# First u tile made, turned and split inside the dense products, last u tile's sum kept on chip, in a graph-convolution and expert-FFN kernel

## The chip, the cores and the metric

One Trainium2 (trn2) chip, one core. The time is device microseconds of one execution. The median of 3 runs of the kernel before is 1846.38 us (1842.35 to 1847.08).

## What is computed

One layer of a relational graph convolution with a gate, then a mixture of experts. Sizes: N = 1250 rows, D = 1024, R = 8 relations, 20000 edges (`src`, `dst`, `edge_type_8`).

```python
x0 = x                                     # [1250, 1024] f32
xl = layernorm(x0)
# relational graph convolution
u = xl @ root + bias
for r in range(8):
    u += segment_mean(xl[src] where type == r, by dst) @ weight[r]
# gate; w_gate is [2048, 1024]: its upper half meets u, its lower half meets xl
z = concatenate([u, xl], axis=1) @ w_gate + b_gate
x1 = x0 + tanh(u) * z + xl * (1 - z)
# router and experts on layernorm(x1)
logits = layernorm(x1) @ router_w + router_b      # 9 columns, top 2 of softmax
out = x1 + sum of gated expert outputs (gelu FFN, 1024 -> 512 -> 1024, 8 experts)
```

## The kernel before

The 1250 rows make T = 10 tiles of 128. D is KT = 8 blocks of 128, and every output is made in two halves of H = 512 columns. All products are exact to float32 by a split: each operand is a high and a low part, and three matmuls (low x high, high x low, high x high) stand for one. ScalarE makes a high part by a copy, VectorE the low part by a subtraction.

**Dense stage** (the block from L223). The normed rows are turned once and kept on chip, split, as xT_hi and xT_lo. Then come UNITS = 10 weight matrices (8 relations, the root, the half of the gate that meets xl), two halves each, ten tiles each: SLOTS = 200 slots. In a slot TensorE runs `product` (24 dense matmuls, L752 to L754) into one of four banks of `ps_y`. ScalarE copies the bank to `y_out` (L497, semaphore `s_ysb`), and SP stores it to `y_scratch` in DRAM (`store_tile`, L274). SP also loads the next weights in four parts (`load_w`, L258); ScalarE makes `w_hi` (L491), VectorE `w_lo` (L558).

**Gathers in the same slots.** From slot 103 and again from slot 163 a slot also carries a piece of the sums over edges. GpSimd gathers rows of `y_scratch` by edge into `msg` (L420). ScalarE scales and copies them to `part_hi` (L515), VectorE makes the low part and the selection matrix (L698, L700), and TensorE adds them into `ps_u` behind the slot's product (`gather_up`, L794 and L797). There are 2T = 20 such sums: k = 0 to 9 for relations 0 to 4, k = 10 to 19 for the rest. `take_part(k)` on VectorE (L715 for k >= 10) takes a sum out. For k < 10 the bias is added and the result is stored in `u_scratch`; for k >= 10 the stored first part is loaded again into the single buffer `u_sb` (`load_part`, L289), added, and stored (`store_part`, L284). With the shares of 4 and 3 slots, k = 17, 18 and 19 end in slots 193, 196 and 199. The block ends when SP has seen all stores land.

**Gate stage** (the block from L869). Per tile: SP loads the u row block (L882), the root product (L885), the gate product of xl (L890) and x (L892). `make_u` on VectorE adds u and root (L994). TensorE turns u by eight transposes into `ps_tu` (`turn_u`, L1077). ScalarE (L941, `high_u`) and VectorE (L998, `low_u`) split it into uT_hi and uT_lo. `gate(t)` on TensorE starts each half with one matmul of three rows that adds `b_gate` (L1105) and follows with 24 dense matmuls (L1110 to L1112). Among those of the first half stand the transposes of tile t + 1. The last quarter of the gate weights' second half is split here too (`last_high` L957, `last_low` L1003). The b_gate rows are split by `rows_hi` (L962, ScalarE) and `rows_z` (L1055, VectorE, semaphore `g_rlo`). Then ScalarE and VectorE make tanh, norms, x1 and its norm.

ScalarE's order at the stage's start is `last_high` x4, `rows_hi`, `high_u(0)`, `tanh(0)`, `norm(0)`, `high_u(1)`, `copy_z(0, 0)`. VectorE's is constants, `last_low` x2, `make_u(0)`, `last_low` x2, `make_u(1)`, `rows_z`, `low_u(0)`, `make_u(2)`, `difference(0)`, `low_u(1)`. Each engine runs its queue in order, and all orders are written out by hand.

The **expert stage** follows and is not touched.

Of the kernel before, what the change touches and what calls it, by code (L numbers as in the profile page):

```python
# [17 lines left out]
def build_program(nc, x, src, dst, typ, w_all, bias, b_gate, router_w, router_b, w1, w2, out):  # L18
# [10 lines left out]
    P = 128  # L29
    N, D = x.shape  # L30
# [42 lines left out]
    with ctx:  # L73
# [33 lines left out]
        w_lo = [sb(weights, f"w_lo{i}", [P, KT, H], F32R) for i in range(2)]  # L107
        s_w = [sem(f"w_loaded{i}") for i in range(4)]
        s_whi, s_wlo = sem("w_hi_made"), sem("w_lo_made")

        with ExitStack() as ph:
            xT_hi = sb(ph, "xT_hi", [P, KT, NP], F32R)
            xT_lo = sb(ph, "xT_lo", [P, KT, NP], F32R)
# [8 lines left out]
            with ExitStack() as early:  # L122
# [4 lines left out]
                edge_i = sb(early, "edge_i", [EP, 3, EC], I32)  # L127
                tile_i = sb(early, "tile_i", [EP, EC], I32)
                edge_f = sb(early, "edge_f", [EP, 7, EC], F32)
                ohT_all = sb(early, "ohT", [P, 2, T, EC], BF16)  # L130
                slot_i = sb(early, "slot_i", [EP, EC], I32)
                rec = sb(early, "rec", [EP, EC, 4], I32)
# [4 lines left out]
                cnt = sb(early, "cnt", [TR, 2, P], F32)  # L137
                rec_buf = sb(early, "rec_buf", [EP, 2, SC, 4], I32)
                scat_idx = sb(early, "scat_idx", [P, 2, SC], I32)
            ohT = ohT_all[0:EP, :, :, :]  # L140
# [12 lines left out]
            bias_sb = sb(ph, "bias_sb", [P, D], F32)  # L153
# [3 lines left out]
            idx_late = sb(ph, "idx_late", [P, 4], I32)  # L157
            win_late = sb(ph, "win_late", [P, 4], F32)
# [43 lines left out]
            q_bias = sem("bias_loaded")  # L202

            assert NPIECE == 2 * T
            y_view = y_dram.rearrange("(u t p) (h n) -> u t p h n", t=T, p=P, h=2)
# [17 lines left out]
            with nc.Block() as block:  # L223
# [22 lines left out]
                def _(sp):  # L246
# [232 lines left out]
                def _(act):  # L479
                    def xT_high(t):  # L480
                        act.wait_ge(s_xT, t + 1)
                        nc.scalar.activation(xT_hi[:, :, t * P:(t + 1) * P],
                                             ps_t.rearrange("p b (k c) -> p (b k) c", c=P), ACT.Copy).then_inc(s_xhi, 1)
# [51 lines left out]
                    for u in range(GA, UNITS):  # L535
                        for half in range(2):
                            for t in range(T):
# [5 lines left out]
                                if s + 1 in at:  # L543
                                    slot(act, at[s + 1], kept, scale)

                @block.vector
                def _(dve):
# [13 lines left out]
                    def xT_low(t):  # L561
                        dve.wait_ge(s_xhi, t + 1)
                        nc.vector.tensor_tensor(xT_lo[:, :, t * P:(t + 1) * P],
                                                ps_t.rearrange("p b (k c) -> p (b k) c", c=P),
                                                xT_hi[:, :, t * P:(t + 1) * P].bitcast(F32), ALU.subtract).then_inc(s_xlo, 1)
# [137 lines left out]
                    def take_part(k):  # L703
# [17 lines left out]
                    for s in range(2 * GA * T, SLOTS):  # L721
# [7 lines left out]
                        if s + 1 in at:  # L729
                            slot(dve, at[s + 1], kept, select)  # L730
                    take_part(2 * T - 1)

                @block.tensor
                def _(pe):
# [12 lines left out]
                    def product(n, half, t, first=False):  # L747
                        if not (first and t < 4):
                            pe.wait_ge(s_ysb, n * T + t - 3)
                        for k in range(KT):  # L750
                            hi, lo = xT_hi[:, k, t * P:(t + 1) * P], xT_lo[:, k, t * P:(t + 1) * P]
# [69 lines left out]
                    with pe.Fori(2, GA) as u:  # L821
                        for half in range(2):
                            multiply(u * 2 + half, half)
                    for n in range(2 * GA, 2 * UNITS):
                        multiply(n, n % 2, lambda t: gather_up(at[n * T + t]) if n * T + t in at else None)


        with ExitStack() as ph:
# [7 lines left out]
            uT_hi = sb(ph, "uT_hi", [P, 2, D], F32R)  # L836
            uT_lo = sb(ph, "uT_lo", [P, 2, D], F32R)
# [23 lines left out]
            g_u, g_ut, g_uhi, g_ulo = sem("u_made"), sem("u_transposed"), sem("uT_hi_made"), sem("uT_lo_made")  # L861
# [5 lines left out]
            g_n2t, g_n2c, g_log = sem("xn2_transposed"), sem("xn2T_copied"), sem("logits_made")  # L867

            with nc.Block() as block:  # L869
                @block.sync  # L870
                def _(sp):
# [6 lines left out]
                    def load_u(t):  # L878
# [3 lines left out]
                        sp.dma_start(u_sb[:, t % 4, :], u_t[t, :, :]).then_inc(g_ul[t % 4], 16)  # L882
# [11 lines left out]
                    load_u(0)  # L894
                    load_u(1)
# [3 lines left out]
                    sp.dma_start(rows[2:3, 0:NX1], router_b).then_inc(g_par[0], 16)  # L899
                    sp.dma_start(rw[:, :, :], router_w.rearrange("(k p) e -> p k e", p=P)).then_inc(g_par[1], 16)  # L900
# [19 lines left out]
                def _(act):  # L920
                    def tanh(t):
# [3 lines left out]
                        nc.scalar.activation(tanh_u[:, t % 2, :], u_sb[:, t % 4, :], ACT.Tanh).then_inc(g_tanh, 1)  # L925
# [37 lines left out]
                    high_u(0)  # L963
# [18 lines left out]
                def _(dve):  # L982
# [8 lines left out]
                    def make_u(t):  # L991
                        dve.wait_ge(g_ul[t % 4], 16 * (t // 4 + 1))
                        dve.wait_ge(g_yr[t % 2], 16 * (t // 2 + 1))
# [694 lines left out]
```

## Time and profile before

| | us |
|---|---|
| median of 3 runs (lowest, highest) | 1846.38 (1842.35, 1847.08) |
| the profiled execution's own time | 1844.24 |
| its span, first to last instruction | 1842.2 |
| TensorE matmuls busy | 1753.7 (95%) |
| VectorE busy | 803.7 (44%) |
| ScalarE busy | 611.5 (33%) |
| GpSimd busy | 736.8 (40%) |
| mean granted TensorE clock | 0.974 of full |

Times in the rows count from the span's start. PE is TensorE's matmuls, PEld its weight loads, DVE VectorE, ACT ScalarE, POOL GpSimd, SPq SyncE's DMA queue. In brackets stands how long the engine was idle before, and behind `<-` what ended that. A matmul's duration overlaps the next one's, so in a dense stretch the distance of two starts is its price. The dense stage ends near 1311 to 1320, the gate stage near 1507.

### The profile page before, as it was taken

The numbers are of one execution on the slowest core, as the hardware profiler recorded it, in microseconds if no ns is written. First come the engines' busy times: TensorE is split into PE (matmuls) and PEld (weight loads), VectorE is DVE, ScalarE is ACT, GpSimd is POOL, SyncE is SP. The second block draws the span as 40 slices with busy tenths as digits, with TensorE's granted clock in tenths as the row PEclk, the third lists the DMA queues.
The fourth block names the chain that finished last, engine by engine and source line by source line (L and its number), as shares of the span: only waits on it lengthen the run. The fifth ranks groups of instructions, "written<-read, shape, count | busy, mean of one in ns | idle before, by whom it ended". The sixth has DMA issues, their size and how long they took to land. (4 is left out here: it accounts for less than half of the span.)

```text
span 1842.2 us, 26701 instructions
## 1 busy us (share of the span) xinstructions
PE 1753.7 (95%) x8018; PEld 1432.0 (78%) x8019; DVE 803.7 (44%) x1236; ACT 611.5 (33%) x712; POOL 736.8 (40%) x841
## 2 busy tenths in 40 slices
PE   6999999999999999999999999999599967999996
PEld 5888888888888788887888888887477756888885
DVE  8863421011111244444454445545566665536441
ACT  2311111111111333443444344444433325435431
POOL 0007777776776556555533233334000000223221
PEclk9999999999999999999999999999799976999998
DMA  6323332333221567656666567677645438868753
GB/s 209 112 97 88 93 94 64 83 93 113 97 91 46 187 207 229 204 186 198 203 222 223 195 226 251 230 260 235 244 165 196 158 147 302 231 169 255 210 140 69
DMA packets 127678, 314.13 MB, mean 171 GB/s; under 512 B 22957, under 2 KB 23332, under 8 KB 127580
## 3 DMA queue, kind: packets, MB, share of 16 engines
q1 hardware_dynamic: 81820, 187.24, 29.1%
q0 software_dynamic: 42912, 117.91, 22.9%
q10 hardware_dynamic: 2848, 7.74, 1.1%
q8 instruction: 54, 0.88, 0.2%
q14 instruction: 44, 0.36, 0.1%
HBM read 221.80 MB, written 90.84 MB: 170 GB/s over the span
## 5 line engine op out<-in xcount | busy, mean ns | idle before, releaser
L752 PE MATMUL ps_y<-w_hi,xT_lo 128*128 128x512 f32 x1600 | 629.0, 393 | 8.1 <-DVE w_lo L558 2.5
L754 PE MATMUL ps_y<-w_hi,xT_hi 128*128 128x512 f32 x1600 | 625.2, 391 | 0.0
L753 PE MATMUL ps_y<-w_lo,xT_hi 128*128 128x512 f32 x1600 | 624.3, 390 | 0.0
L497 ACT ACTIVATE y_out<-ps_y 128x512 f32<-128x512 f32 x200 | 119.5, 598 | 780.4 <-PE ps_y L754 771.4
L698 DVE SCALAR_TENSOR_TENSOR msg<-msg,winv,part_hi 128x1024 f32 x176 | 225.5, 1281 | 349.9 <-ACT part_hi L515 349.9
L752 PEld LDWEIGHTS ps_y<-w_hi,xT_lo 128*128 128x128 f32 x1600 | 301.0, 188 | 78.2 <-issue 11.1
L754 PEld LDWEIGHTS ps_y<-w_hi,xT_hi 128*128 128x128 f32 x1600 | 301.0, 188 | 63.8
L753 PEld LDWEIGHTS ps_y<-w_lo,xT_hi 128*128 128x128 f32 x1600 | 301.2, 188 | 62.5
L420 POOL DMA_INDIRECT msg<-y_scratch,row_idx x176 | 185.6, 1054 | 335.3 <-PE ps_u L797 283.0
L558 DVE TENSOR_TENSOR w_lo<-w_stage,w_hi 128x1024 fp32r<-128x1024 f32 x84 | 99.4, 1218 | 325.9 <-ACT w_hi L491 325.9
L515 ACT ACTIVATE part_hi<-msg,winv 128x1024 fp32r x176 | 193.6, 1145 | 109.0 <-PE ps_u L797 63.4
L353 POOL DMA_INDIRECT slot_scratch<-rec_buf,scat_idx x160 | 202.6, 1266 | 62.9 <-issue 50.9
L382 POOL DMA_INDIRECT win_buf<-winv_scratch,idx_buf x104 | 108.8, 1046 | 46.0 <-issue 23.8
L794 PE MATMUL ps_u<-part_hi,sel 128*128 128x512 f32 x352 | 111.3, 397 | 1.9 <-DVE sel L700 1.6
L797 PE MATMUL ps_u<-msg,sel 128*128 x352 | 109.8, 393 | 0.0
L404 POOL DMA_INDIRECT win_late<-winv_scratch,idx_late x72 | 79.4, 1102 | 32.1 <-issue 16.5
L491 ACT ACTIVATE w_hi<-w_stage 128x1024 fp32r<-128x1024 f32 x84 | 84.9, 1050 | 0.5 <-ACT y_out L497 0.5
L1236 POOL IOTA tok_id<- 128x10 f32 x1 | 0.2, 160 | 208.9 <-POOLq L869 208.9
L794 PEld LDWEIGHTS ps_u<-part_hi,sel 128*128 128x128 f32 x352 | 65.3, 188 | 19.7 <-DVE sel L700 5.3
L797 PEld LDWEIGHTS ps_u<-msg,sel 128*128 128x128 f32 x352 | 66.1, 188 | 15.7
L1415 DVE TENSOR_TENSOR w_lo<-e_stage,w_hi 128x1024 fp32r<-128x1024 f32 x64 | 75.2, 1219 | 5.0 <-ACT w_hi L1328 5.0
L1110 PE MATMUL ps_z<-w_hi,uT_lo 128*128 128x512 f32 x160 | 76.8, 480 | 0.0
(262 smaller groups left out, 1970.5 us busy)
## 6 DMA issues: line engine op xcount, KB each, us to landing
y_scratch<-y_out SPq DMA_DIRECT2D x190, 256.0 KB, 2.1
w_stage<-w_all SPq DMA_DIRECT2D x88, 512.0 KB, 5.0
e_stage<-w SPq DMA_DIRECT2D x64, 512.0 KB, 5.4
u_scratch<-u_sb SPq DMA_DIRECT2D x20, 512.0 KB, 2.9
u_sb<-u_scratch SPq DMA_DIRECT2D x10, 512.0 KB, 5.0
u_rows<-u_scratch SPq DMA_DIRECT2D x10, 512.0 KB, 4.7
y_root<-y_scratch SPq DMA_DIRECT2D x10, 512.0 KB, 5.5
y_gate<-y_scratch SPq DMA_DIRECT2D x10, 512.0 KB, 4.6
```

What stands on the lines that cost most here:

```text
L353: pool.indirect_dma_start(slot_dram, bass.IndirectOffsetOnAxis(scat_idx[0:EP, b, c:c + 1], 0), rec_buf[:, b, c, :], None, bounds_check=CH ...
L382: pool.indirect_dma_start(win_buf[:, b, c:c + 1], None, winv_dram, bass.IndirectOffsetOnAxis(idx_buf[:, b, c:c + 1], 0), bounds_check=TR * ...
L420: pool.indirect_dma_start(msg[:, j, :].bitcast(F32), None, y_dram[0:units * NP, :], bass.IndirectOffsetOnAxis(row_idx[:, h, j % 2:j % 2 + ...
L497: nc.scalar.activation(y_out[:, t % 2, :], ps_y[:, (half * T + t) % 4, :], ACT.Copy).then_inc(s_ysb, 1)
L515: nc.scalar.activation(part_hi[:, j, :], msg[:, ds((i % 2) * 2 + j, 1), :].bitcast(F32).rearrange("p a n -> p (a n)"), ACT.Copy, scale=win ...
L558: nc.vector.tensor_tensor(w_lo[half][:, 2 * q:2 * q + 2, :], w_stage[:, q, :, :], w_hi[half][:, 2 * q:2 * q + 2, :].bitcast(F32), ALU.subt ...
L698: nc.vector.scalar_tensor_tensor(m, m.bitcast(F32), winv[:, ds(g, 1)], part_hi[:, j, :].bitcast(F32), ALU.mult, ALU.subtract)
L752: nc.tensor.matmul(ps_y[:, (half * T + t) % 4, :], lo, w_hi[half][:, k, :], start=(k == 0), stop=False)
L753: nc.tensor.matmul(ps_y[:, (half * T + t) % 4, :], hi, w_lo[half][:, k, :], start=False, stop=False)
L754: i = nc.tensor.matmul(ps_y[:, (half * T + t) % 4, :], hi, w_hi[half][:, k, :], start=False, stop=(k == KT - 1))
L794: nc.tensor.matmul(ps_u[:, k % 2, h, :], sel[j][:, :], part_hi[:, j, h * H:(h + 1) * H], start=False, stop=False, skip_group_check=True)
L797: m = nc.tensor.matmul(ps_u[:, k % 2, h, :], sel[j][:, :], low[:, h * H:(h + 1) * H], start=False, stop=False, skip_group_check=True)
```

## The change

- The first u tile is finished inside the dense stage. In slot 190 SP loads the stored u tile 0 into a new buffer `u_first`, and the root product of tile 0 into `bias_sb`. In slot 193 VectorE adds them. In slot 198, behind that slot's gather matmuls, TensorE turns the result by eight transposes into two banks of `ps_y`. ScalarE copies it to uT_hi (slot 198), and VectorE makes uT_lo behind its last selections.
- The last u tile stays on chip. In slot 194 SP loads its first part into `u_last`; `take_part(19)` adds into `u_last`; the last `store_part` and the wait for it are gone, and so is the tile's load in the gate stage.
- Memory for this: uT_hi and uT_lo move out of the gate stage and hold tiles 0 and 1 of xT until then. `bias_sb` is `u_last`. Small arrays of the sort and the late gathers are views into `u_last` and `u_first`.
- The gate stage: no load, sum, transposes or split for tile 0. SP issues the three rows first, then the loads of tile 1. The row matmul is the last of each half instead of the first, and only it waits for `g_rlo`. The transposes of tile 1 stand in the second half of `gate(0)`, two behind each of k = 1 to 4. VectorE's start is `last_low` x4, `rows_z`, `make_u(1)`, `difference(0)`, `low_u(1)`, `make_u(2)`. ScalarE's `copy_z(0, 0)` is ahead of `high_u(1)`. TensorE's wait for `g_par[1]` is at tile 3.

```diff
@@ SP, dense stage
+                                if s == SLOTS - T:
+                                    sp.wait_ge(q_ust, 16 * (T + 1))
+                                    sp.dma_start(u_first[:, :], u_view[0, :, :]).then_inc(q_first, 16)
+                                    sp.wait_ge(q_ue, T)
+                                    sp.wait_ge(s_yst[0], 16 * ((2 * ROOT + 1) * (T // 2) + 1))
+                                    sp.dma_start(bias_sb[:, :], y_dram[ROOT * NP:ROOT * NP + P, :]).then_inc(q_first, 16)
                                 k = end_of.get(at.get(s - 3))
-                                if k is not None and T <= k < 2 * T - 1:
+                                if k is not None and T <= k < 2 * T - 2:
                                     load_part(k - T + 1)
-                    store_part(2 * T - 1)
-                    sp.wait_ge(q_ust, 16 * 2 * T)
+                                if s == SLOTS - T + 4:
+                                    sp.wait_ge(g_u, 1)
+                                    sp.dma_start(u_last[:, :], u_view[T - 1, :, :]).then_inc(q_last, 16)
+                    sp.wait_ge(q_ust, 16 * (2 * T - 1))
@@ ScalarE, dense stage
+                                if s == SLOTS - 2:
+                                    act.wait_ge(g_ut, 1)
+                                    nc.scalar.activation(uT_hi[:, 0, :], ps_y[:, 0:2, :].rearrange("p a n -> p (a n)"),
+                                                         ACT.Copy).then_inc(g_uhi, 1)
@@ VectorE, dense stage
+                        elif k == 2 * T - 1:
+                            dve.wait_ge(q_last, 16)
+                            nc.vector.tensor_tensor(u_last[:, :], summed, u_last[:, :], ALU.add).then_inc(q_ue, 1)
...
+                        if s == SLOTS - T + 3:
+                            dve.wait_ge(q_first, 32)
+                            nc.vector.tensor_tensor(u_first[:, :], u_first[:, :], bias_sb[:, :], ALU.add).then_inc(g_u, 1)
+                    dve.wait_ge(g_uhi, 1)
+                    nc.vector.tensor_tensor(uT_lo[:, 0, :], ps_y[:, 0:2, :].rearrange("p a n -> p (a n)"),
+                                            uT_hi[:, 0, :].bitcast(F32), ALU.subtract).then_inc(g_ulo, 1)
                     take_part(2 * T - 1)
@@ TensorE, dense stage
+                    def turn_first():
+                        pe.wait_ge(g_u, 1)
+                        pe.wait_ge(s_ysb, SLOTS - 2)
+                        for k in range(KT):
+                            i = nc.tensor.transpose(ps_y[:, k // 4, (k % 4) * P:(k % 4 + 1) * P], u_first[:, k * P:(k + 1) * P], ident[:, :])
+                        i.then_inc(g_ut, 1)
...
+                            if n * T + t == SLOTS - 2:
+                                turn_first()
@@ gate stage, SP
-                    load_u(0)
-                    load_u(1)
                     sp.wait_ge(g_cst, 1)
                     sp.dma_start(rows[0:1, :], b_gate).then_inc(g_par[0], 16)
                     sp.dma_start(rows[1:2, :], b_gate).then_inc(g_par[0], 16)
                     sp.dma_start(rows[2:3, 0:NX1], router_b).then_inc(g_par[0], 16)
+                    load_u(1)
@@ gate stage, ScalarE
-                    high_u(0)
...
+                        if t == 0:
+                            copy_z(t, 0)
                         if t + 1 < T:
                             high_u(t + 1)
-                        copy_z(t, 0)
+                        if t >= 1:
+                            copy_z(t, 0)
@@ gate stage, VectorE
-                    last_low(0)
-                    last_low(1)
-                    make_u(0)
-                    last_low(2)
-                    last_low(3)
-                    make_u(1)
+                    for q in range(4):
+                        last_low(q)
                     dve.wait_ge(g_rhi, 1)
                     nc.vector.scalar_tensor_tensor(rows_z[:, :], rows_hi[:, :].bitcast(F32), minus[:, :], rows[:, :], ALU.mult, ALU.add).then_inc(g_rlo, 1)
-                    low_u(0)
-                    make_u(2)
+                    make_u(1)
                     difference(0)
                     low_u(1)
+                    make_u(2)
@@ gate stage, TensorE, in gate(t)
-                            nc.tensor.matmul(ps_z[:, h, :], pick_z[:, :], rows_z[:, w], start=True, stop=False)
...
                                 if k == KT - 1:
-                                    m.then_inc(g_z, 1)
-                                if h == 0 and t + 1 < T:
+                                    if t == 0 and h == 0:
+                                        pe.wait_ge(g_rlo, 1)
+                                    nc.tensor.matmul(ps_z[:, h, :], pick_z[:, :], rows_z[:, w], start=False, stop=True).then_inc(g_z, 1)
+                                if t == 0 and h == 1 and 1 <= k <= 4:
+                                    turn_u(1, 2 * k - 2)
+                                    turn_u(1, 2 * k - 1)
+                                if h == 0 and 1 <= t < T - 1:
                                     turn_u(t + 1, k)
@@ gate stage, TensorE, start
-                    each(turn_u, 0)
-                    pe.wait_ge(g_cst, 6)
-                    pe.wait_ge(g_rlo, 1)
-                    pe.wait_ge(g_par[1], 16)
                     for t in range(T):
+                        if t == 3:
+                            pe.wait_ge(g_par[1], 16)
                         gate(t)
```

## Rows read from the trace of the kernel before

**Rows 1.** The page's forty slices: granted clock of TensorE, tenths of full speed
```profile
PEclk9999999999999999999999999999799976999998
```

**Rows 2.** Lists of waits, TensorE and SP's queue: total us, times, longest
```profile
PE ps_tu L1077 <- DVE u_rows L994: 15.5, 1, 15.5
...
PE ps_z L1105 <- DVE uT_lo L998: 3.9, 1, 3.9
...
SPq L223 <- DMA u_scratch<-u_sb: 2.2, 1, 2.2
```

**Rows 3.** Timeline, end of the dense stage: start, duration, engine, line, output<-input [idle before]
```profile
1309.55 0.34 SPq L274 DMA_DIRECT2D y_scratch<-y_out  x1
...
1310.11 0.63 PE L797 MATMUL ps_u<-msg,sel 128*128 x2
1310.40 0.51 SPq L289 DMA_DIRECT2D u_sb<-u_scratch  x1
1315.65 1.22 DVE L715 TENSOR_TENSOR u_sb<-ps_u,u_sb 128x1024 f32<-128x1024 f32 x1 [8.57 <-DMA u_sb<-u_scratch]
1316.90 0.32 SPq L284 DMA_DIRECT2D u_scratch<-u_sb  x1
1319.92 0.32 SPq L882 DMA_DIRECT2D u_rows<-u_scratch  x1
```

**Rows 4.** Timeline, start of the gate stage and its tile 0
```profile
1319.94 3.90 ACT L957 ACTIVATE w_hi<-w_stage 128x1024 fp32r<-128x1024 f32 x4 [10.42 <-PEq L223]
...
1321.95 2.34 DVE L1003 TENSOR_TENSOR w_lo<-w_stage,w_hi 128x1024 fp32r<-128x1024 f32 x2
...
1324.26 0.60 SPq L892 DMA_DIRECT2D xr<-x  x1
...
1327.90 1.06 ACT L962 ACTIVATE rows_hi<-rows 3x1024 fp32r<-3x1024 f32 x1 [4.07 <-DMA rows<-router_b]
...
1329.63 1.27 DVE L1055 SCALAR_TENSOR_TENSOR rows_z<-rows_hi,minus,rows 3x1024 fp32r<-3x1024 f32 x1
...
1332.17 0.76 PE L1105 MATMUL ps_z<-rows_z,pick_z 3*128 3x512 f32 x1 [3.92 <-DVE uT_lo L998]
...
1341.59 0.49 PE L1105 MATMUL ps_z<-rows_z,pick_z 3*128 3x512 f32 x1
1341.70 1.03 ACT L941 ACTIVATE uT_hi<-ps_tu 128x1024 fp32r<-128x1024 f32 x1 [7.72 <-PE ps_tu L1077]
...
1342.01 0.50 PE L1110 MATMUL ps_z<-w_hi,uT_lo 128*128 128x512 f32 x1
...
1342.76 1.23 DVE L998 TENSOR_TENSOR uT_lo<-ps_tu,uT_hi 128x1024 fp32r<-128x1024 f32 x1 [6.30 <-ACT uT_hi L941]
...
1347.67 0.50 PE L1105 MATMUL ps_z<-rows_z,pick_z 3*128 3x512 f32 x1
```

**Rows 5.** Windows, TensorE: stretch, its length, PE busy (matmuls), granted clock, DMA share, GB/s
```profile
1313.00:1314.00 1.00, 0.00 (x0) 0.71 1.02 383
...
1337.00:1338.00 1.00, 1.00 (x6) 0.84 1.03 401
```

**Rows 6.** Timeline, expert stage: eight transposes in a row at full clock
```profile
1593.01 1.03 PE L1599 MATMUL ps_x<-ident,xg 128*128 128x128 f32 x8
```

**Rows 7.** DMA issues: KB each, median us to landing; first two 1235 to 1345
```profile
y_scratch<-y_out SPq DMA_DIRECT2D x11, 256.0 KB, 2.2
...
xr<-x SPq DMA_DIRECT2D x2, 512.0 KB, 7.2
...
xr<-x SPq DMA_DIRECT2D x9, 512.0 KB, 5.4
```

**Rows 8.** Timeline, ScalarE in slot 194: scaling of two gathered messages
```profile
1274.07 2.31 ACT L515 ACTIVATE part_hi<-msg,winv 128x1024 fp32r x2 [1.56 <-POOLq L446]
```

**Rows 9.** Timeline, gate stage: load of xr of tile 2, its use
```profile
1353.03 0.79 SPq L892 DMA_DIRECT2D xr<-x  x1
...
1362.40 1.23 ACT L931 ACTIVATE xnr<-xr,affine,stats 128x1024 f32<-128x1024 f32 x1
```

More of the change, by code:

```diff
@@ L107, in build_program @@
         w_lo = [sb(weights, f"w_lo{i}", [P, KT, H], F32R) for i in range(2)]
+        uT_hi = sb(weights, "uT_hi", [P, 2, D], F32R)
+        uT_lo = sb(weights, "uT_lo", [P, 2, D], F32R)
+        u_first = sb(weights, "u_first", [P, D], F32)
+        u_last = sb(weights, "u_last", [P, D], F32)
+        bias_sb = u_last
         s_w = [sem(f"w_loaded{i}") for i in range(4)]
         s_whi, s_wlo = sem("w_hi_made"), sem("w_lo_made")
+        g_u, g_ut, g_uhi, g_ulo = sem("u_made"), sem("u_transposed"), sem("uT_hi_made"), sem("uT_lo_made")
         with ExitStack() as ph:
-            xT_hi = sb(ph, "xT_hi", [P, KT, NP], F32R)
-            xT_lo = sb(ph, "xT_lo", [P, KT, NP], F32R)
+            xT_hi = sb(ph, "xT_hi", [P, T - 2, D], F32R)
+            xT_lo = sb(ph, "xT_lo", [P, T - 2, D], F32R)
             y_out = sb(ph, "y_out", [P, 2, H], F32)
@@ L136, in build_program @@
                 pre_i = sb(early, "pre_i", [P, 24], I32)
-                cnt = sb(early, "cnt", [TR, 2, P], F32)
                 rec_buf = sb(early, "rec_buf", [EP, 2, SC, 4], I32)
                 scat_idx = sb(early, "scat_idx", [P, 2, SC], I32)
+            rec = u_last[0:EP, 0:4 * EC].bitcast(I32).rearrange("p (c w) -> p c w", w=4)
+            cnt = u_last[0:TR, 4 * EC:4 * EC + 2 * P].rearrange("k (a c) -> k a c", a=2)
+            lent = u_first[0:EP, 0:5 * EC].bitcast(I32).rearrange("p (a c) -> p a c", c=EC)
+            edge_i, tile_i, slot_i = lent[:, 0:3, :], lent[:, 3, :], lent[:, 4, :]
             ohT = ohT_all[0:EP, :, :, :]
@@ L156, in build_program @@
             win_buf = sb(ph, "win_buf", [P, 2, 4], F32)
-            idx_late = sb(ph, "idx_late", [P, 4], I32)
-            win_late = sb(ph, "win_late", [P, 4], F32)
+            idx_late = u_first[:, D - 8:D - 4].bitcast(I32)
+            win_late = u_first[:, D - 4:D]
             s_x = [sem(f"x_loaded{i}") for i in range(2)]
@@ L202, in build_program, with xT @@
             q_bias = sem("bias_loaded")
+            q_first, q_last = sem("first_u_and_root_loaded"), sem("last_part_loaded")
             assert NPIECE == 2 * T
+            def xT(hi, t):
+                if t < 2:
+                    return (uT_hi if hi else uT_lo)[:, t, :]
+                return (xT_hi if hi else xT_lo)[:, t - 2, :]
             y_view = y_dram.rearrange("(u t p) (h n) -> u t p h n", t=T, p=P, h=2)
@@ L835, in build_program @@
             z_sb = sb(ph, "z_sb", [P, D], F32)
-            uT_hi = sb(ph, "uT_hi", [P, 2, D], F32R)
-            uT_lo = sb(ph, "uT_lo", [P, 2, D], F32R)
             x1 = sb(ph, "x1", [P, 2, D], F32)
@@ L867, in build_program, with u_row @@
             g_n2t, g_n2c, g_log = sem("xn2_transposed"), sem("xn2T_copied"), sem("logits_made")
+            def u_row(t):
+                if t in (0, T - 1):
+                    return (u_last if t else u_first)[:, :]
+                return u_sb[:, t % 4, :]
             with nc.Block() as block:
@@ L881, in load_u @@
                             sp.wait_ge(g_ut, t - 3)
-                        sp.dma_start(u_sb[:, t % 4, :], u_t[t, :, :]).then_inc(g_ul[t % 4], 16)
+                        if t < T - 1:
+                            sp.dma_start(u_sb[:, t % 4, :], u_t[t, :, :]).then_inc(g_ul[t % 4], 16)
                         if t >= 2:
@@ L991, in make_u @@
                     def make_u(t):
-                        dve.wait_ge(g_ul[t % 4], 16 * (t // 4 + 1))
-                        dve.wait_ge(g_yr[t % 2], 16 * (t // 2 + 1))
-                        nc.vector.tensor_tensor(u_sb[:, t % 4, :], u_sb[:, t % 4, :], y_root[:, t % 2, :], ALU.add).then_inc(g_u, 1)
+                        if t < T - 1:
+                            dve.wait_ge(g_ul[t % 4], 16 * ((t + 3) // 4))
+                        dve.wait_ge(g_yr[t % 2], 16 * ((t + 1) // 2))
+                        nc.vector.tensor_tensor(u_row(t), u_row(t), y_root[:, t % 2, :], ALU.add).then_inc(g_u, 1)
                     def low_u(t):
@@ L1076, in turn_u @@
                                 pe.wait_ge(g_ulo, t)
-                        m = nc.tensor.transpose(ps_tu[:, k // 4, (k % 4) * P:(k % 4 + 1) * P], u_sb[:, t % 4, k * P:(k + 1) * P], ident[:, :])
+                        m = nc.tensor.transpose(ps_tu[:, k // 4, (k % 4) * P:(k % 4 + 1) * P], u_row(t)[:, k * P:(k + 1) * P], ident[:, :])
                         if k == KT - 1:
@@ L1109, in gate @@
                                 c = slice(k * P, (k + 1) * P)
-                                nc.tensor.matmul(ps_z[:, h, :], uT_lo[:, t % 2, c], w_hi[h][:, k, :], start=False, stop=False)
+                                nc.tensor.matmul(ps_z[:, h, :], uT_lo[:, t % 2, c], w_hi[h][:, k, :], start=(k == 0), stop=False)
                                 nc.tensor.matmul(ps_z[:, h, :], uT_hi[:, t % 2, c], w_lo[h][:, k, :], start=False, stop=False)
-                                m = nc.tensor.matmul(ps_z[:, h, :], uT_hi[:, t % 2, c], w_hi[h][:, k, :], start=False, stop=(k == KT - 1))
+                                nc.tensor.matmul(ps_z[:, h, :], uT_hi[:, t % 2, c], w_hi[h][:, k, :], start=False, stop=False)
                                 if k == KT - 1:
-                                    m.then_inc(g_z, 1)
-                                if h == 0 and t + 1 < T:
+                                    if t == 0 and h == 0:
[5 more added lines that the diff above has]
+                                if h == 0 and 1 <= t < T - 1:
                                     turn_u(t + 1, k)
```

23 lines of the change are left out of this document (9 added, 14 removed).

## The prediction

> **What bounds the kernel now.** I read first the page's forty slices: the granted clock dips in few of them [rows 1], and TensorE is busy for 95% of the span by the table above. So time can be won only where TensorE stands idle or runs at the lower clock. The list of its waits puts the largest of the whole run at the transposes of u tile 0, 15.5 us, and 3.9 us more at the first gate product, right behind it [rows 2]. The timeline explains both. The last matmuls end at 1310.74 (1310.11 + 0.63). Then the last u part makes a trip: load issued 1310.40, added 1315.65, stored 1316.90, and the stage closes only when the store has landed; SP's first issue of the gate stage stands at 1319.92 [rows 3]. Call that instant B. Behind B tile 0 of u is loaded again, added, turned and split, and the first gate matmul starts at 1332.17 [rows 4]. The clock windows show the third part of the price: full clock until about 1313.4 (a mean of 0.71 in that microsecond), half of it until about 1337.3 [rows 5]. So the first 5.1 us of the gate products run at 1.2 GHz instead of 2.4. The other engines matter here only as links of this chain.
>
> **The close of the dense stage.** Removed: the load of the last part behind its last gather (it is on chip from slot 194 on), its store, and the wait for the store. Left are three ends. (1) The last y store: issued 1309.55, landed 2.2 us later, at 1311.8. (2) TensorE's end at 1310.74. (3) One VectorE add of 1.22 us behind that. In front of all three are now eight transposes in slot 198. Eight of them at full clock take 1.03 us in the expert stage [rows 6]; in a dense stream a little of that overlaps, and a stop at a new semaphore may add 0.2: between 0.8 and 1.3, I take 1.0, as the row has it. TensorE then ends at 1311.75, the y store at 1312.8, the add at about 1313.2 (with 0.2 for the signal). From the landed store to the first operation of the next stage it took 0.5 us: SP waited 2.2 us for it [rows 2], 1316.90 + 0.32 + 2.2 = 1319.4, and issued at 1319.92. So B = 1313.7: **6.2 us less**. The last quarter of the gate weights is loaded near 1311; at the 5.25 us of the load beside it (1310.40 to 1315.65) it lands at 1316.2, B + 2.5, and ScalarE wants it at B + 2.95, after three splits.
>
> **From B to the second half of gate tile 0.** Load, add, transposes and split of tile 0 leave the chain. TensorE can start near B + 0.2 with the first half of tile 0. Its 24 dense matmuls take 0.227 us each (6.08 us from 1341.59 to 1347.67, less 0.66 for the row matmul and its switches), 5.4 in all. But the row matmul, once first, is now the last of the half and waits for `g_rlo`, which sits at the end of VectorE's queue: 2.0 us from B to the first `last_low` (1319.92 to 1321.95), four of them at 1.17 (2.34 for two), 4.7, then `rows_z` 1.27, and 0.14 for the signal: B + 8.1. ScalarE's side is earlier: four splits, 3.90 us, then `rows_hi`, 1.06. Before, `rows_hi` waited 4.07 us, until 1327.90, for a 4 KB load behind four loads of 512 KB. Now the three rows are first in the queue. They are issued near B + 2 and land 2.2 us later if they are as quick as a y store [rows 7], or 6 us later as before: `rows_hi` ends at B + 5.3, covered, or near B + 9, where it costs 2.3 us. The queue ahead of them is empty, so I take the first. TensorE then stands some 2.5 us before `g_rlo`, and its second half is dense from B + 8.1 + 0.42 = B + 8.55 (1341.59 to 1342.01 is that step). Before, this matmul stood at 1342.01 = B + 22.1: **13.55 us less**. If the clock falls in the 2 us at the boundary, it costs nothing: 5.1 us at half clock and the rest at full end the first half near B + 8, no later than `g_rlo`.
>
> Here a rule can be weighed. The windows show the clock falling 2.7 us after TensorE's last matmul [rows 5]. The Trainium skill, "TensorE: Matmul & The Clock Gate", Part 1, says that the half clock is the default and that activity releases it; by that every stop long enough is paid for again behind it. That is rival B.
>
> **What goes back.** (1) The eight transposes of u tile 1 move from the first half to the second, 1.03 us for eight [rows 6]: **1.0 us**. (2) Gate tile 1 needs `uT_lo` of its tile. The last transpose ends near B + 8.55 + 5 x 0.68 + 1.0 = B + 13.0; high split to low split 1.06, low 1.23 [rows 4], signal 0.15: B + 15.4. TensorE gets there at B + 8.55 + 5.4 + 1.0 + 0.66 = B + 15.6. No wait, and no slack. ScalarE must be free at B + 13.0, but `norm(0)` is ahead in its queue and waits for `xr`. Before, `xr` was issued at B + 4.34 and there 7.2 us later [rows 4, 7], at B + 11.5, with 3.1 MB in the queue. Now 2.1 MB are in it, from about B + 2.2 on. My estimate is two thirds of the 10 us that the queue took, B + 2.2 + 7 to 8: about B + 10; about 3 us later (two norms, one copy) ScalarE is free, B + 13. Just in time. (3) `make_u(2)` is now behind `low_u(1)` on VectorE and ends at about B + 16.6; TensorE asks at B + 16.2: **0.45 us** of new wait.
>
> **Edits costed at nothing.** ScalarE's copy to `uT_hi` in slot 198 (1.03) and VectorE's `uT_lo` (1.23) lie beside the product of slot 199: VectorE was idle for 8.57 us before 1315.65, so from 1307.1 on [rows 3]. Without that cover they would stand in front of the last y copy and the last add, 1 us each. The sum of u_first, one more VectorE operation of 1.22 in slot 193, stands behind that slot's selections and delays the sum of u tile 7, whose bank is wanted two tiles later; without that slack the next gather would wait up to 1.22. The layout of xT changes no size that TensorE reads. One load fewer of tile 0 and of tile 9 in the gate stage is hidden; so is `g_par[1]`, now asked for at tile 3. SP's new waits (`q_first`'s sources, `g_u`) hold up the y stores behind them, these ScalarE's next copies, and these the products; all of them are due a slot or more ahead of need, `g_u` right behind the sum near 1272 for a load that is used near 1312.
>
> **Sum.** 6.2 + 13.55 - 1.0 - 0.45 = 18.3 us. The span of 1842.2 becomes 1823.9. With the 2.0 around it (1844.24 less 1842.2) that run's time becomes 1825.9. It lay 2.1 below the median of the three, so 1846.4 becomes 1828.1.
>
> **Rivals.** (A) *xr comes late.* At its old 7.2 us from an issue at B + 4.2 it is there at B + 11.4, gate tile 1 starts 1.2 us later: 1829.3. For it: the old landing was in just such a queue. Against: a third less stands in it. (B) *The clock falls in the wait for `g_rlo`.* The second half then starts at half clock. Before, 5.1 us of dense work passed until it rose [rows 4, 5], which costs half of that, 2.6 us: 1830.7. For it: 2.5 us is close to the 2.7 after which it fell. Against: it is shorter, and dense work lies on both sides. (C) *The moved loads meet the message gathers.* Three loads of 512 KB enter slots 190 to 194. At 1274.07 ScalarE already waited 1.56 us for a gathered message [rows 8], and the load into u_last is issued near 1273. Its cost is between nothing (the message is not the last to come) and the 5.25 us of such a load, once: I put it at 4 if it happens, 1832. (D) *The gate stage eats the gain.* TensorE now starts 12 us earlier against its loads. If `xr`, which SP issues only behind x1 of two tiles before, fell behind, every tile would pay. `xr` of tile 2 was issued at 1353.03 and first used at 1362.40 [rows 9], 9.4 us for a landing of 5.4 (median of nine [rows 7]). It decides from a landing above 9.4; at 12 in eight tiles it costs 21 us, 2.7 more than is won: 1849, slower than before. Against it: only the first two tiles lose their lead, later loads are paced by the same work as before. (E) *It doesn't do what it says*: turning tile 0 waits for its sum after all, or several of the above add up, and the time is within 0.3% of 1846.
>
> **Chances.** Forecast 0.42, A 0.15, B 0.20, C 0.13, D 0.05, E 0.05. The bound of "same" is 0.3%, 5.5 us, about what a measurement of this kernel can tell from no change. Hence faster 0.90, same 0.05, slower 0.05. The range: downward the forecast less 3.6 us, for medians of runs that lie 4.7 apart and a boundary cheaper than I put it; upward C with 2.5 of the same spread: 1824.5 to 1834.5.
>
> **What would show it.** In the new trace: the wait of 15.5 us gone, TensorE idle about 2 us at the boundary; SP's first issue near 1313.7; `rows_z` near B + 6.8; a wait of some 2.5 us before the row matmul of the first half; the first dense matmul of tile 1 near 1329.3; a short wait at the first transpose of tile 2; no wait of gather matmuls in slots 190 to 199. I am wrong if the clock is at half behind `g_rlo`, if `rows_hi` starts after B + 6, or if the stage's end still hangs on a transfer.

## The result

| | before | changed |
|---|---|---|
| median of 4 runs, us | 1845.47 | 1830.7 |
| lowest to highest | 1842.35 to 1847.08 | 1828.3 to 1830.94 |
| the profiled execution's own time | 1844.24 | 1828.3 |
| its span | 1842.2 | 1826.2 |
| mean granted clock | 0.974 | 0.98 |

The ratio is 0.9914, with a 95% interval of 0.9902 to 0.9926: 15.9 us less, between 13.7 and 18.1. The medians lie 14.8 apart. The forecast was 1828.1 with a gain of 18.3, the range 1824.5 to 1834.5. So the median lies in the range, while the gain is smaller than forecast.

TensorE's list of waits in the changed kernel, in total us, times and longest; the lines that answer to [rows 2], and in front the one for `xn2T`, the turned norm of x1 that the router reads:

```profile
PE ps_log L1138 <- ACT xn2T L998: 5.6, 10, 1.1
...
PE ps_z L1159 <- DVE rows_z L1099: 2.2, 1, 2.2
...
PE ps_z L1153 <- PEq L235: 1.7, 1, 1.7
...
PE ps_tu L1121 <- DVE u_rows L1042: 0.6, 2, 0.4
PE ps_z L1153 <- DVE uT_lo L1046: 0.2, 1, 0.2
```

The 15.5 and 3.9 us of [rows 2] are gone. In their place stand 1.7 at the boundary, 2.2 before the row matmul, 0.6 and 0.2 at the next tiles. The first line read before:

```profile
PE ps_log L1094 <- ACT xn2T L953: 3.3, 3, 1.1
```

The timeline from the close of the dense stage to gate tile 1, which answers to [rows 3] and [rows 4]:

```profile
1301.45 1.04 PE L859 MATMUL ps_y<-ident,u_first 128*128 128x128 f32 x8
1302.24 0.49 PE L783 MATMUL ps_y<-w_hi,xT_lo 128*128 128x512 f32 x1
...
1308.66 0.34 SPq L286 DMA_DIRECT2D y_scratch<-y_out  x1
...
1309.23 0.62 PE L828 MATMUL ps_u<-msg,sel 128*128 x2
1309.98 1.22 DVE L737 TENSOR_TENSOR u_last<-ps_u,u_last 128x1024 f32<-128x1024 f32 x1 [3.58 <-PEq L835]
1311.51 3.90 ACT L1002 ACTIVATE w_hi<-w_stage 128x1024 fp32r<-128x1024 f32 x4 [2.88 <-PEq L235]
1311.53 0.47 PE L1153 MATMUL ps_z<-w_hi,uT_lo 128*128 128x512 f32 x1 [1.68 <-PEq L235]
...
1315.32 1.05 ACT L1007 ACTIVATE rows_hi<-rows 3x1024 fp32r<-3x1024 f32 x1
...
1318.07 1.27 DVE L1099 SCALAR_TENSOR_TENSOR rows_z<-rows_hi,minus,rows 3x1024 fp32r<-3x1024 f32 x1
...
1319.39 0.50 PE L1159 MATMUL ps_z<-rows_z,pick_z 3*128 3x512 f32 x1 [2.18 <-DVE rows_z L1099]
1319.82 0.50 PE L1153 MATMUL ps_z<-w_hi,uT_lo 128*128 128x512 f32 x1
...
1321.86 1.24 ACT L976 ACTIVATE xnr<-xr,affine,stats 128x1024 f32<-128x1024 f32 x1 [4.55 <-DMA xr<-x]
...
1327.09 0.50 PE L1153 MATMUL ps_z<-w_hi,uT_lo 128*128 128x512 f32 x1 [0.16 <-DVE uT_lo L1046]
```

The stage closes 0.3 us behind the add of 1309.98, and TensorE stands 1.7 us. The gate stage starts at 1311.51, which is B. (SP's own first issue in the stage, by which the prediction names B, is now that of the three rows at B + 1.2, behind VectorE's clear of their buffer; ScalarE's first copy, 0.02 us from it before, is the mark here.) `rows_hi` does not wait for its load, `rows_z` starts at B + 6.6, the second half of tile 0 at B + 8.3, gate tile 1 at B + 15.6. In the windows, which answer to [rows 5], the clock stays full through both stops:

```profile
1310.00:1311.00 1.00, 0.00 (x0) 1.00 1.02 195
...
1318.00:1319.00 1.00, 0.00 (x0) 1.00 1.26 219
```

**Where the time went.** I cut both traces at the same instructions and take the differences of the stretches:

| stretch | before | changed | difference | forecast |
|---|---|---|---|---|
| start to ScalarE's copy of slot 190 | 1241.80 | 1239.99 | -1.8 | 0 |
| to its copy of slot 199 (eight transposes) | 67.12 | 68.05 | +0.93 | +1.0 |
| to the first dense matmul, second half of gate tile 0 | 33.09 | 11.78 | -21.3 | -20.75 |
| this half (transposes of tile 1 moved in) | 6.09 | 7.27 | +1.2 | +1.0 |
| gate tile 1 to the last half of tile 9 | 134.23 | 137.96 | **+3.7** | +0.45 |
| this last half to the last copy of z | 7.71 | 8.28 | **+0.6** | 0 |
| last copy of z to the first transpose of a hidden tile | 72.43 | 73.01 | +0.6 | 0 |
| from there to the end | 279.73 | 279.86 | +0.1 | 0 |

They add up to the 16.0 by which the spans differ. I do not count the first row as the change: nothing in it is edited but addresses and views, and in the eight other traces, whose work there is the same, the copy of slot 190 stands between 1240.2 and 1241.6. I take the seventh for scatter too: it is 72.3 to 74.5 us in the ten traces, with the moments at which the clock falls and rises in it. Without these two the change is worth 14.8 in the traces, as in the medians. The forecast's own terms came within 0.6 us. What it left out is the gate stage: 4.3 us are given back there, 3.85 of them unforeseen.

### The profile page after: what moved, and what is told of

Read it like the earlier page. It is cut to its first block and busy times, and to the rows that moved or that the text cites. A ratio compares the mean times of both kernels' runs of the same rounds, so it can differ in the third digit from the quotient of the medians.

```text
span 1826.2 us, 26697 instructions
## 1 busy us (share of the span) xinstructions
PE 1751.4 (96%) x8018; PEld 1429.1 (78%) x8019; DVE 803.1 (44%) x1236; ACT 611.3 (33%) x712; POOL 737.0 (40%) x841
## 5 line engine op out<-in xcount | busy, mean ns | idle before, releaser
L783 PE MATMUL ps_y<-w_hi,xT_lo 128*128 128x512 f32 x1280 | 501.4, 392 | 1.2
L785 PE MATMUL ps_y<-w_hi,xT_hi 128*128 128x512 f32 x1280 | 499.3, 390 | 0.0
L784 PE MATMUL ps_y<-w_lo,xT_hi 128*128 128x512 f32 x1280 | 498.7, 390 | 0.0
L785 PEld LDWEIGHTS ps_y<-w_hi,xT_hi 128*128 128x128 f32 x1280 | 240.3, 188 | 50.5
L784 PEld LDWEIGHTS ps_y<-w_lo,xT_hi 128*128 128x128 f32 x1280 | 240.4, 188 | 50.0
L783 PE MATMUL ps_y<-w_hi,uT_lo 128*128 128x512 f32 x320 | 127.2, 397 | 7.0 <-DVE w_lo L581 2.5
L785 PE MATMUL ps_y<-w_hi,uT_hi 128*128 128x512 f32 x320 | 125.6, 392 | 0.0
L784 PE MATMUL ps_y<-w_lo,uT_hi 128*128 128x512 f32 x320 | 125.4, 392 | 0.0
L424 POOL DMA_INDIRECT u_first<-winv_scratch,u_first x72 | 79.4, 1103 | 32.1 <-issue 16.5
L783 PEld LDWEIGHTS ps_y<-w_hi,uT_lo 128*128 128x128 f32 x320 | 60.6, 189 | 24.2 <-issue 6.7
```

Of the source, the lines that this page charges most:

```text
L783: nc.tensor.matmul(ps_y[:, (half * T + t) % 4, :], lo, w_hi[half][:, k, :], start=(k == 0), stop=False)
L784: nc.tensor.matmul(ps_y[:, (half * T + t) % 4, :], hi, w_lo[half][:, k, :], start=False, stop=False)
L785: i = nc.tensor.matmul(ps_y[:, (half * T + t) % 4, :], hi, w_hi[half][:, k, :], start=False, stop=(k == KT - 1))
```

## Experiments

Each was timed beside the kernel before on the same chip: E1 to E4 on one (1844.96 us for the kernel before), E5 to E8 on another (1846.04). I had two theories of the 4.3 us. **Cover:** the row matmul now stands ahead of the last transpose and router step of each half, so these and all behind them are late by its 0.43 us, and what it used to cover lies open. **Order:** VectorE's new order, the lost lead of the loads, or z being ready later.

**E1: the row matmul in front again**, except in the first half of tile 0.

```diff
+                            late = t == 0 and h == 0
+                            if not late:
+                                nc.tensor.matmul(ps_z[:, h, :], pick_z[:, :], rows_z[:, w], start=True, stop=False)
                             for k in range(KT):
...
-                                    if t == 0 and h == 0:
+                                    if late:
                                         pe.wait_ge(g_rlo, 1)
```

> The changed kernel with the row matmul put back to the front of every half, except the first half of tile 0, where it must wait for g_rlo. Cover theory: the row matmul (0.43 us with its switch) used to lie between the last transpose of xn2 and the router's first matmul and covered ScalarE's copy to xn2T; in the changed kernel TensorE waits 0.3 to 0.4 us there in each of tiles 3 to 9. Then the list of TensorE's waits shows xn2T again as before (3.3 us in 3 waits instead of 5.6 in 10), the gate stage is some 2.7 to 3.5 us shorter than in the changed kernel, and the time is near 1827.5. Order theory (the loss comes from VectorE's new order and the lost lead of the loads): the waits stay and the time stays near 1830.7.

1828.34 us, ratio 0.9909 (0.9893 to 0.9926). The medians alone do not tell it from the changed kernel. The trace does. TensorE's waits in E1:

```profile
PE ps_log L1138 <- ACT xn2T L998: 3.3, 3, 1.1
```

This is the line of before. Tiles 3 to 9, from tile 3's first dense matmul to that of the last half, take 106.89 us in E1, 106.89 before and 109.76 in the changed kernel. So 2.87 us of the loss come and go with the place of this one matmul, with VectorE's order and the loads as in the changed kernel. Of the order theory only z being ready later is left, which this edit takes back too; E8 tells that apart. The median did not come down by the whole 4 us. In the traced execution, at least, two rivals of the prediction came true together: `xr` landed at B + 12.6, and the clock fell in tile 0. E1, windows of TensorE (length, busy, granted clock, DMA share, GB/s):

```profile
1319.00:1320.00 1.00, 0.00 (x0) 1.00 1.13 181
1320.00:1321.00 1.00, 0.56 (x2) 1.00 0.93 378
1321.00:1322.00 1.00, 1.00 (x5) 1.00 0.92 312
1322.00:1323.00 1.00, 1.00 (x7) 0.73 1.01 394
1323.00:1324.00 1.00, 1.00 (x5) 0.50 1.02 418
...
1325.00:1326.00 1.00, 1.00 (x5) 0.57 1.00 397
```

The stop before the row matmul is the same 2.2 us; the clock falls at about 1322.5, two microseconds after TensorE is at work again, and is back at about 1325.9. The half then takes 9.7 us instead of 7.3, with 1.0 of it the wait for `uT_lo` behind the late `xr`.

**E2: the kernel before, with the row matmul last** and nothing else.

```diff
-                            nc.tensor.matmul(ps_z[:, h, :], pick_z[:, :], rows_z[:, w], start=True, stop=False)
...
                                 if k == KT - 1:
-                                    m.then_inc(g_z, 1)
+                                    nc.tensor.matmul(ps_z[:, h, :], pick_z[:, :], rows_z[:, w], start=False, stop=True).then_inc(g_z, 1)
```

> The kernel before with one edit of the change alone: the row matmul last in every half. Cover theory: seven waits of 0.3 to 0.4 us for xn2T appear, about 2.7 us, plus up to 0.5 at the stage's tail, where the last copy of z comes 0.43 later: 1848.5. Order theory: nothing in this kernel's order or lead is changed, so 1845.5, as before.

1848.65 us against 1844.96, ratio 1.0021 (1.0011 to 1.003): slower by 3.9 us, between 2.0 and 5.5. Waits in E2:

```profile
PE ps_tu L1077 <- DVE u_rows L994: 15.7, 2, 15.4
...
PE ps_log L1094 <- ACT xn2T L953: 5.6, 10, 1.1
```

The waits for `xn2T` are those of the changed kernel, and a second, short wait of `turn_u` has come. Tiles 3 to 9 take 109.71. From gate tile 1 to the last copy of z it is 3.9 us more than before, against 3.85 unforeseen in the changed kernel: one edit alone brings the whole loss. The traced execution was the slowest of ten, 1854.16; the excess lies behind this stretch (284.6 us in the last one of the table, 279.7 before), and nothing is read from there.

**E8: turns first, then the row.** The changed kernel, with its last `if` behind the transposes and the router.

```diff
+                                if h == 1 and t >= 2:
+                                    turn_n2(t - 2, k)
                                 if k == KT - 1:
                                     if t == 0 and h == 0:
                                         pe.wait_ge(g_rlo, 1)
                                     nc.tensor.matmul(ps_z[:, h, :], pick_z[:, :], rows_z[:, w], start=False, stop=True).then_inc(g_z, 1)
-                                if h == 1 and t >= 2:
-                                    turn_n2(t - 2, k)
```

> The changed kernel with one thing moved: in the last step of each half the transposes and the router stand ahead of the row matmul instead of behind it. The row matmul is still the last of the half and z is ready as late as in the changed kernel. Cover theory: the 0.43 us are again between the last transpose of xn2 and the router's first matmul, so the waits for xn2T in tiles 3 to 9 go, as in the kernel with the row matmul first; 1828. If the loss came from z being ready later, the waits stay: 1830.7.

1825.71 us, ratio 0.9895 (0.9879 to 0.9912), beside 1831.52 and 0.9928 (0.9911 to 0.9944) for the changed kernel on the same chip. z is ready as late as there, the matmul is the same, and tiles 3 to 9 take 106.89. So it is not z being late, but what stands behind the row matmul. The same place (between tiles 5 and 6) in three timelines of TensorE; before:

```profile
1424.07 0.27 PE L1086 MATMUL ps_tn<-ident,xn 128*128 128x128 f32 x1
1424.27 0.50 PE L1105 MATMUL ps_z<-rows_z,pick_z 3*128 3x512 f32 x1
1424.70 0.50 PE L1110 MATMUL ps_z<-w_hi,uT_lo 128*128 128x512 f32 x1
...
1425.69 0.39 PE L1094 MATMUL ps_log<-rows,pick 3*128 3x9 f32 x2
```

changed:

```profile
1405.20 0.50 PE L1159 MATMUL ps_z<-rows_z,pick_z 3*128 3x512 f32 x1
1405.63 0.33 PE L1130 MATMUL ps_tn<-ident,xn 128*128 128x128 f32 x1
1405.71 0.48 PE L1153 MATMUL ps_z<-w_hi,uT_lo 128*128 128x512 f32 x1
...
1407.08 0.39 PE L1138 MATMUL ps_log<-rows,pick 3*128 3x9 f32 x2 [0.31 <-ACT xn2T L998]
```

E8:

```profile
1404.97 0.27 PE L1130 MATMUL ps_tn<-ident,xn 128*128 128x128 f32 x1
1405.18 0.50 PE L1168 MATMUL ps_z<-rows_z,pick_z 3*128 3x512 f32 x1
1405.60 0.50 PE L1153 MATMUL ps_z<-w_hi,uT_lo 128*128 128x512 f32 x1
...
1406.60 0.38 PE L1138 MATMUL ps_log<-rows,pick 3*128 3x9 f32 x2
```

ScalarE's copy between them, in the same order:

```profile
1424.38 1.03 ACT L953 ACTIVATE xn2T<-ps_tn 128x1024 f32<-128x1024 f32 x1 [5.73 <-PE ps_tn L1086]
```

```profile
1406.00 1.03 ACT L998 ACTIVATE xn2T<-ps_tn 128x1024 f32<-128x1024 f32 x1 [5.82 <-PE ps_tn L1130]
```

```profile
1405.28 1.03 ACT L998 ACTIVATE xn2T<-ps_tn 128x1024 f32<-128x1024 f32 x1 [5.73 <-PE ps_tn L1130]
```

From the last transpose of xn2 to the router's first matmul there are 1.62 us before and 1.63 in E8, enough for the copy and two signals: the router starts 0.28 or 0.29 behind the copy's end. In the changed kernel it would be about 1.1 (0.08 to the first dense matmul, and 0.99 from there as before). It has to wait, starts 0.05 behind the copy's end, and 1.1 becomes 1.45. So the margin before was about 0.24 us, and what the row matmul's place covered is 0.63 less 0.08, or 0.55. From that first dense matmul to the router's it takes 0.99 us before and 1.37 changed; the difference is the same to 0.02 in tiles 3 to 8, and 0.47 in tile 9. The other two pieces have the same cause. In tile 2 (0.6) the last transpose of u is late, hence `uT_lo`, hence VectorE's chain and `make_u(3)`; in the last half (0.6) the copy to xn2T, which stands ahead of z's copy on ScalarE, is late. Both are gone in E8: 7.06 us for the first half of tile 2 (7.07 before, 7.65 changed) and 7.70 for the last half.

**E3: only the last u tile stays on chip**, in the kernel before. Not shown are the buffer, `take_part(19)` and the gate stage's last tile, edited as in the change.

```diff
-                                if k is not None and T <= k < 2 * T - 1:
+                                if k is not None and T <= k < 2 * T - 2:
                                     load_part(k - T + 1)
-                    store_part(2 * T - 1)
-                    sp.wait_ge(q_ust, 16 * 2 * T)
+                                if s == SLOTS - T + 4:
+                                    sp.wait_ge(q_ue, T)
+                                    sp.wait_ge(q_ust, 16 * T)
+                                    sp.dma_start(u_last[:, :], u_view[T - 1, :, :]).then_inc(q_last, 16)
+                    sp.wait_ge(q_ust, 16 * (2 * T - 1))
...
```

> The kernel before with the other edit alone: the last u tile's sum stays on chip (its first part is loaded in slot 194, cnt is a view into it); tile 0 still makes its whole trip in the gate stage. By the sum: the stage's end comes 6.2 to 6.6 us earlier and everything behind moves by that: 1839. TensorE is still idle long enough for the clock to fall to half, and the first 5 us of the gate products stay at half. Rival (transfers): the last quarter of the weights is now still under way when the loads of tiles 0 and 1 start, so these land later and only 5 us are won: 1840.5.

1836.91 us, ratio 0.9961 (0.9947 to 0.9975): 7.2 us less, between 4.6 and 9.8. From the copy of slot 199 to SP's first issue of the gate stage it took 11.0 us before and 3.6 here, 7.4 less. The gain expected was low by 1 us, because it took 6.2 to 6.6 from a sum that has the transposes in it; they are not in this kernel. The loads did not collide: the first half begins 16.8 us behind that copy, 23.95 before.

**E4: only the first u tile is made ahead.** The changed kernel, the last part's trip put back.

```diff
-                                if s == SLOTS - T + 4:
+                                if s == SLOTS - 1:
                                     sp.wait_ge(g_u, 1)
+                                    sp.wait_ge(q_ust, 16 * (2 * T - 1))
                                     sp.dma_start(u_last[:, :], u_view[T - 1, :, :]).then_inc(q_last, 16)
...
-                    sp.wait_ge(q_ust, 16 * (2 * T - 1))
+                    sp.wait_ge(q_ue, 2 * T)
+                    sp.dma_start(u_view[T - 1, :, :], u_last[:, :]).then_inc(q_ust, 16)
+                    sp.wait_ge(q_ust, 16 * 2 * T)
```

> The changed kernel with the last u part's trip put back: loaded behind slot 199, added, stored, store awaited. By the sum it loses the 6.2 to 6.6 us of the boundary: 1837.2. TensorE is idle some 8 us there, so the clock falls, and the first half of tile 0 runs at half clock. Price nothing by the forecast (g_rlo comes 8 us after the stage's start and hides it): 1837.2. If the clock rises late, up to 2.4 us more: 1839.6.

1839.4 us, ratio 0.997 (0.9958 to 0.9981). By the medians it is 8 to 9 us above the changed kernel. The boundary itself is longer by 7.8 (11.3 from the copy of slot 199 to B, 3.5 there); in the trace another 1.5 lie between the last copy of z and the hidden tiles, which is the scatter named above. The clock did what was expected. E4, windows and the row matmul:

```profile
1315.00:1316.00 1.00, 0.00 (x0) 0.94 0.15 61
...
1326.00:1327.00 1.00, 1.00 (x6) 0.94 1.04 333
```

```profile
1328.84 0.50 PE L1162 MATMUL ps_z<-rows_z,pick_z 3*128 3x512 f32 x1
```

TensorE starts at 1320.66 at half clock and is at full only from 1326.1. The first half ends so late that the 2.2 us before the row matmul shrink to nothing, and the row matmul starts at B + 8.2 (B = 1320.64), against B + 7.9 in the changed kernel. Half clock in a stretch that has a later end anyway cost 0.3 us, for 5.4 us of it.

**E5: the changed kernel again.**

> The changed kernel once more, on the same chip as the next three, to see what differs from run to run. In the first trace the granted clock stayed full through both stops of TensorE (1.7 us at the boundary, 2.2 us before the row matmul), xr landed 10.3 us after the stage's start, and TensorE waited 5.6 us in 10 times for xn2T. If these waits for xn2T come from the order of the instructions they are the same again; clock and xr may differ. 1830.7, or up to 2.6 more if the clock falls.

1831.52 us. The waits for `xn2T` are 5.6 us in 10 once more, and tiles 3 to 9 take 109.78. The clock stayed full, `xr` came at B + 10.5.

**E6: a longer stop.** Two clears in front of `rows_z`.

```diff
+                    for i in range(2):
+                        nc.vector.memset((xn2, x1)[i // 2][:, i % 2, :], 0.0)
                     dve.wait_ge(g_rhi, 1)
```

> The changed kernel with two clears of 128x1024 (unused buffers, some 0.9 us each) ahead of rows_z on VectorE, so that TensorE stands 4.0 us instead of 2.2 before the row matmul. Clock theory: a stop of this length drops the granted clock for certain, within it or shortly behind it, and the second half of tile 0 starts at half clock: 1.8 us of wait and up to 2.6 of clock, 1833 to 1835. Against it: the clock stays full, and only the 1.8 us are paid: 1832.5.

1833.61 us, ratio 0.9933 (0.9916 to 0.9949), 2.1 above E5 by the medians; these do not separate the two answers. The trace does:

```profile
1321.91 0.79 PE L1161 MATMUL ps_z<-rows_z,pick_z 3*128 3x512 f32 x1 [4.19 <-DVE rows_z L1101]
```

```profile
1321.00:1322.00 1.00, 0.09 (x1) 0.89 1.02 401
...
1328.00:1329.00 1.00, 1.00 (x6) 0.70 0.96 385
```

After a stop of 4.2 us the clock falls at about 1321.8 and is back at about 1328.6. The second half takes 9.8 us instead of 7.3 or 7.4: 2.4 us for the clock, 2.0 for the wait. Half of this does not reach the median; the ends of the interval allow it, and the traced execution was the slowest of the four (1835.34; the others 1831.53 to 1834.31), so what the clock did in those is not known.

**E7: no stop, and row matmul first.** The row matmul is first in every half of tiles 1 to 9. In tile 0 the row matmul of the first half is issued inside the second, behind k = 3; VectorE has `low_u(1)` ahead of `make_u(2)` and `difference(0)`, ScalarE `high_u(1)` and `copy_z(0, 0)` ahead of `norm(0)`.

```diff
+                                if late and h == 1 and k == 3:
+                                    pe.wait_ge(g_rlo, 1)
+                                    nc.tensor.matmul(ps_z[:, 0, :], pick_z[:, :], rows_z[:, 0:H], start=False, stop=True).then_inc(g_z, 1)
...
+                                if t == 0 and h == 1 and 4 <= k <= 5:
+                                    for q in range(4):
+                                        turn_u(1, 4 * (k - 4) + q)
...
```

> A version meant to be faster than the changed one. Row matmul first in every half of tiles 1 to 9. In tile 0 TensorE does not stop between the halves: the row matmul of the first half is issued behind k = 3 of the second half, the eight transposes of tile 1 behind k = 4 and 5. VectorE: low_u(1) ahead of make_u(2) and difference(0). ScalarE: high_u(1) and copy_z(0, 0) ahead of norm(0), so that xr is off the chain. If the stop before g_rlo, the late xr and the waits for xn2T are what the changed kernel lost, it saves 2.1 at tile 0 and 3 behind it: 1825.5, and the clock has no stop to fall in. If not: 1829 or more.

1825.07 us, ratio 0.9894 (0.9877 to 0.991), the fastest measured, though E8 with its simple edit is within 0.7. TensorE's second half starts 5.5 us after its first (8.3 in the changed kernel), the clock stays full, and tile 1 starts 14.1 us after tile 0 (15.6). Part of what the stop gave is lost again: TensorE waits 0.6 us for `uT_lo` of tile 1 and 0.4 for a `turn_u`. By the medians, what the missing stop is worth is not told apart from E8, which keeps it.

## Why the prediction came out as it did

**What bounds the kernel: right.** Both waits of [rows 2] went, down to the 1.7 and 2.2 us that were forecast near 2 and 2.5, and the clock at half with them; the stretch that holds them shrank by 21.3 us, 20.75 forecast.

**The close of the dense stage: right.** The transposes cost 0.93 (1.0 forecast), ScalarE's `uT_hi` and VectorE's `uT_lo` lay beside slot 199, no gather waited longer than before, and rival C did not show. Without the transposes the boundary gained 7.4 to 7.8 (7.2).

**From B to the second half: right.** `rows_hi` at B + 3.8, `rows_z` at B + 6.6, dense at B + 8.3 (8.55 forecast). The choice of the lower bound for the rows' load was the right one. That half clock in the first half is free was borne out by E4, to 0.3 us.

**What goes back: right in kind.** Transposes and the wait for `uT_lo` 1.2 (1.0). For `make_u(2)`, the first half of tile 1 takes 7.48 us against 7.08, 0.4 more (0.45 forecast); the list of waits shows only 0.2 of it as idle.

**The step that failed** is in "Edits costed at nothing": the place of the row matmul. I moved it to the end of tile 0's first half and asked only who waits for it there, `g_rlo`. The same edit puts it, in every half that has such steps, ahead of the last transpose and router step, which it used to follow. I did not name what it had covered, ScalarE's copy to xn2T, whose margin before was 0.24 us against the 0.55 that were taken away. The price is 3.9 us: 2.87 in tiles 3 to 9, 0.5 in tile 2, 0.6 in the last half. With it the sum is 18.3 - 3.9 = 14.4, against 14.8 measured. This was open to reading: the same pair of rows gives the margin in the trace before, and TensorE's list of waits had 3.3 us for that copy already, in the last three tiles, where no gate products lie beside it. That the time still fell in the range is no merit of the sum: its upper end was set for rival C, which did not come.

**Rivals.** B (the clock falls in the wait for `g_rlo`) held in two of the four traces with this stop of 2.2 us: not in the changed kernel and E5, but in E1 and E8; with a 4.2 us stop it held in the one trace. Its price was 1.3 to 2.4 us (2.6 forecast). With the rule of the Trainium skill, "TensorE: Matmul & The Clock Gate", Part 1, that activity releases the clock, the traces agree: in E1 it was full again at 1325.9, with TensorE at work since 1320.4. E1 adds that it can fall after the activity is back, at 1322.5. A (`xr` late): it was there between B + 10.3 and B + 11.6 in the six other traces with this order of loads and at B + 12.6 in E1, where TensorE waited 1.0 us for `uT_lo`. D did not show: tiles 3 to 9 are as long in E1 as before, to 0.01 us, so the loads keep up.

**Still open.** Why the first 1240 us of kernels with equal work differ by up to 1.8 us was not tried; nor was it tried what decides, among equal stops of 2.2 us, whether the clock falls.

## What to carry to other kernels

When an instruction is moved, ask of its old place what it covered, and of its new one what now stands behind it, in every pass of the loop and not only in the one for which it was moved. A wait that stands in the list for a few passes, as the three of 1.1 us here, is a reason to read the margin of the same pair in all the others. Before a stop of 2 us is left in TensorE's stream, look whether the waited-for instruction can be issued a few steps later: E7 did so, and the stop was gone for two short waits of 0.6 and 0.4 us. The simpler E8 was as fast within the noise, so place the instruction first and then look at the stop.

## What the runs showed of the hardware

The granted clock fell 2.3 us (E2) to 5.3 us (E3) after TensorE's last matmul, 2.7 before, 4.1 in E6 and 4.7 in E4, for stops of 4.2 us and more. So the 2.7 of [rows 5] is no bound. After a stop of only 2.2 us it fell in two traces, with TensorE at work for two microseconds again (at 1322.5 in E1 and 1321.5 in E8), and stayed at half for 3.4 us in both. Behind the stop of 1.7 us, in six traces, it stayed full at least until the next stop some 6 us later, and in E7, which has no second one, through the whole gate products.

A matmul of three rows between dense ones takes 0.42 to 0.43 us from start to start, nearly two dense ones (0.227), wherever it stands; a dense matmul right ahead of it takes 0.32 to 0.33 instead.
